# Eight-batch cross-attention layer: stacks of the first two head groups loaded ahead of the second batch's inputs and the constants, with 40 idle matmuls

## What was changed

The constants (seven rows broadcast over the partitions, and three columns) and the second batch's inputs are issued behind the stacks of groups 0 and 1 in iteration -1. The row that V needs has a semaphore of its own; waits for the other nine constants move to the engines' iteration 1. Before iteration -1's round 2, TensorE runs 40 matmuls of 512 columns into a bank that isn't read.

```diff
--- before.py
+++ after.py
@@ -168,6 +168,7 @@
 }
 
 WARM_UP = 12
+KEEP_WARM = 40
 PV_TILES = {"pv13": (1, 3), "pv2": (2,), "pv0": (0,)}
 BANKS = 3
 UNITS = ["n0", "n1", "n2", "n3", "n4", "n5", "n6", "n7", "n8", "n9"]
@@ -317,7 +318,7 @@
 
         weight_loaded = [sem(f"weight_loaded{i}") for i in range(len(WEIGHTS))]
         const_loaded = sem("const_loaded")
-        bias_loaded = sem("bias_loaded")
+        bias_loaded, bv_loaded = sem("bias_loaded"), sem("bv_loaded")
         consts_built = sem("consts_built")
         weight_hi, weight_lo, ff_weight_lo = sem("weight_hi"), sem("weight_lo"), sem("ff_weight_lo")
         ones_built = sem("ones_built")
@@ -435,18 +436,23 @@
                     sp.dma_start(col[:], vec.rearrange("(k p) -> p k", p=P)).then_inc(bias_loaded, 16)
                 for i, dram in ((2, Wv), (3, Wo), (4, W1), (5, W2)):
                     load_weight(i, dram)
-                for col, vec in ((g1_col, ln1_g), (b1n_col, ln1_b), (b1_col, b1)):
-                    sp.dma_start(col[:], vec.rearrange("(k p) -> p k", p=P)).then_inc(const_loaded, 16)
-            for row, vec in ((bv_row[:], bv), (bo_row[:], bo), (g1_row[:], ln1_g), (b1n_row, ln1_b), (b2_row[:], b2),
-                             (g2_row[:], ln2_g), (b2n_row[:], ln2_b)):
-                sp.dma_start(row, vec.rearrange("(o n) -> o n", o=1).broadcast_to([P, D])).then_inc(const_loaded, 16)
+
+            def load_constants():
+                sp.dma_start(bv_row[:], bv.rearrange("(o n) -> o n", o=1).broadcast_to([P, D])).then_inc(bv_loaded, 16)
+                for row, vec in ((bo_row[:], bo), (g1_row[:], ln1_g), (b1n_row, ln1_b),
+                                 (b2_row[:], b2), (g2_row[:], ln2_g), (b2n_row[:], ln2_b)):
+                    sp.dma_start(row, vec.rearrange("(o n) -> o n", o=1).broadcast_to([P, D]))\
+                      .then_inc(const_loaded, 16)
+                with nc.allow_non_contiguous_dma(reason="a few hundred biases and gains, one per partition"):
+                    for col, vec in ((g1_col, ln1_g), (b1n_col, ln1_b), (b1_col, b1)):
+                        sp.dma_start(col[:], vec.rearrange("(k p) -> p k", p=P)).then_inc(const_loaded, 16)
 
             def iteration(it, rep):
                 for r in range(GROUPS):
                     n = 4 * it + r
 
                     off, g = (0, 3) if r == 0 else (1, r - 1)
-                    if live(rep, off) and r != 1:
+                    if live(rep, off) and r != 1 and (rep, r) != (-1, 2):
                         after(sp, st_full, SLOTS * n)
                         sp.sem_inc(sp_passed)
                         load_stack(it + off, g)
@@ -459,7 +465,14 @@
                         elif live(rep, -2):
                             wait_released(sp, it, rep, round_of(rep, "z3"), "z3")
                         sp.dma_start(y_of(rep, -1)[:], x_rows[it - 1]).then_inc(res_loaded, 16)
-                    if r == 1 and live(rep, 2):
+                    if r == 1 and rep == -1:
+                        load_stack(0, 0)
+                        load_stack(0, 1)
+                        sp.wait_ge(x_lo, 1)
+                        sp.wait_ge(c_lo, 1)
+                        load_inputs(1)
+                        load_constants()
+                    if r == 1 and live(rep, 2) and rep >= 0:
                         if live(rep, 1):
                             sp.wait_ge(x_lo, it + 2)
                             sp.wait_ge(c_lo, it + 2)
@@ -469,7 +482,7 @@
                             sp.wait_ge(z_ready, 2 * (it - 2) + u + 1)
                             sp.dma_start(out_rows[it - 2][:, 2 * u:2 * u + 2, :], z[:, 2 * u:2 * u + 2, :])\
                               .then_inc(stored, 16)
-                    if live(rep, off) and r == 1:
+                    if live(rep, off) and r == 1 and rep >= 0:
                         after(sp, st_full, SLOTS * n)
                         sp.sem_inc(sp_passed)
                         load_stack(it + off, g)
@@ -565,9 +578,8 @@
                                             ALU.add).then_inc(y_ready, 1)
 
             def iteration(it, rep):
-                if rep == 0:
-                    pool.wait_ge(const_loaded, 16 * 10)
-
+                if rep == 1:
+                    pool.wait_ge(const_loaded, 16 * 9)
                     nc.gpsimd.tensor_tensor(b2_row[:], b2_row[:], b1n_row, ALU.add).then_inc(consts_built, 1)
                 for r in range(GROUPS):
                     for s in range(SLOTS):
@@ -664,6 +676,8 @@
                 nc.scalar.activation(part[:, 1, c, :], rest[:, j % 2, :], ACT.Copy).then_inc(qk_mid, 1)
 
             def iteration(it, rep):
+                if rep == 1:
+                    act.wait_ge(const_loaded, 16 * 9)
                 for r in range(GROUPS):
                     n = 4 * it + r
                     for s in range(SLOTS):
@@ -688,7 +702,6 @@
                             split_weights(i)
                         act.wait_ge(weight_lo, WEIGHTS_BY_DVE)
                         act.wait_ge(ff_weight_lo, 1)
-                        act.wait_ge(const_loaded, 16 * 10)
 
             high_part(0, c_loaded, c_T, c_in, c_hi)
             split_weights(0)
@@ -787,7 +800,7 @@
                                                    ALU.add, ALU.subtract).then_inc(free, 1)
                 elif name[0] == "V":
                     if rep == 0:
-                        dve.wait_ge(const_loaded, 16 * 10)
+                        dve.wait_ge(bv_loaded, 16)
                         dve.wait_ge(v_cleared, 2)
                     after(dve, pv_done, 16 * it)
                     for i in range(2):
@@ -993,6 +1006,10 @@
 
             def iteration(it, rep):
                 for r in range(GROUPS):
+                    if (rep, r) == (-1, 2):
+                        for _ in range(KEEP_WARM):
+                            nc.tensor.matmul(scores_T[:, 0, :], ident_b[:],
+                                             k_part[:, 0, 0, :], start=True, stop=True)
                     for s in range(SLOTS):
                         if live(rep, 0):
                             scores_for_exp(it, rep, r, s)
```

## The program it belongs to

```python
def _L0_xattn_ref(query, key, values, Wq, bq, Wk, bk, Wv, bv, Wo, bo, ln1_g, ln1_b, W1, b1, W2, b2, ln2_g, ln2_b, mask):
    # query (8, 512, 256) = x; key = values = ctx_1024; 16 heads of 16; mask = 0
    q = (query @ Wq + bq).reshape(b, s, N_HEADS, D_K).transpose(0, 2, 1, 3)
    k = (key @ Wk + bk).reshape(b, s, N_HEADS, D_K).transpose(0, 2, 1, 3)
    v = (values @ Wv + bv).reshape(b, s, N_HEADS, D_K).transpose(0, 2, 1, 3)
    scores = jnp.einsum('bhqd,bhkd->bhqk', q, k) / jnp.sqrt(jnp.float32(D_K))
    allowed = j < i + mask
    scores = jnp.where(allowed, scores, NEG_INF)
    attn = jax.nn.softmax(scores, axis=-1)
    if mask == 0:
        attn = attn.at[:, :, 0, :].set(0.0)
    ctx = jnp.einsum('bhqk,bhkd->bhqd', attn, v)
    ctx = ctx.transpose(0, 2, 1, 3).reshape(b, s, d)
    attn_out = ctx @ Wo + bo
    x = layer_norm(query + attn_out, ln1_g, ln1_b)
    ffn = jax.nn.relu(x @ W1 + b1) @ W2 + b2
    out = layer_norm(x + ffn, ln2_g, ln2_b)
    return out
```

## The kernel as it stood

| what | us |
|---|---|
| median of three runs | 685.82 (682.01 to 687.1) |
| the profiled execution (time and span) | 682.0 |
| TensorE / VectorE / ScalarE / GpSimd busy | 606.1 / 480.7 / 371.1 / 297.6 |
| TensorE's wait for the first stack | 16.73, until 33.59 |
| granted TensorE clock at 8 to 17, 17 to 33.5, 33.5 to 50, 58 to 66 us | 1.00, 0.61, 0.50, 1.00 of full speed |
| share of the DMA engines' time at 8 to 17, 17 to 33.5, 33.5 to 42 us | 0.96, 0.56, 0.62 |

### Profiler output for the unedited kernel

One profiled execution on the slowest core, in us unless ns is written; L12 is line 12 of the kernel. 1 busy time (PEld: TensorE's weight loads), 2 busy tenths in 40 slices (PEclk: granted clock), 3 DMA queues, 4 the chain that ended last, 5 costly groups with the idle time before them and its releaser, 6 DMA issues.

```text
span 682.0 us, 13092 instructions
## 1 busy us (share of the span) xinstructions
PE 606.1 (89%) x4396; PEld 409.4 (60%) x4396; DVE 480.7 (70%) x1031; ACT 371.1 (54%) x647; POOL 297.6 (44%) x295
## 2 busy tenths in 40 slices
PE   5089889999999899989999899989999898897495
PEld 3026446656765577557775576556765574566475
DVE  3186767976788769975797768976797767655545
ACT  4305656675477635674477635675377534672150
POOL 5712426432472437542471437443472326245402
PEclk9658989999999999998999999999999998999679
DMA  8552543531345221630335220730324221000000
GB/s 256 152 95 47 132 72 78 117 60 29 52 128 86 48 43 38 159 64 13 61 121 81 46 46 32 163 60 12 76 58 69 48 48 62 33 1 16 16 1 32
DMA packets 38991, 46.92 MB, mean 69 GB/s; under 512 B 11168, under 2 KB 22304, under 8 KB 38944
## 3 DMA queue, kind: packets, MB, share of 16 engines
q1 hardware_dynamic: 38944, 46.31, 32.2%
HBM read 16.65 MB, written 4.19 MB: 31 GB/s over the span
## 4 chain that ended last, share of the span: by engine, by line
PE 66%; DVE 14%; SPq 10%; issue 4%; ACT 3%; POOL 1%; DMA 1%; DVEq 0%; POOLq 0%; ACTq 0%
PE scratch L861 35%; PE o_ps L928 9%; PE scores_T L911 8%; PE scores L883 7%; SPq L415 7%; DVE hid_lo L772 4%; PE scratch L935 3%; PE scores L893 3%; DVE maxima L719 2%; DVE x_T_lo L772 1%; DVE stat L736 1%; DVE y L819 1%; ACT x_T_hi L658 1%; SPq L442 1%; SPq L439 1%
## 5 line engine op out<-in xcount | busy, mean ns | idle before, releaser
L619 ACT ACTIVATE probs<-scores_T 128x512 f32<-128x512 f32 x320 | 185.8, 596 | 150.1 <-PE scores_T L911 149.2
L883 PE MATMUL scores<-qk_stack 96*128 96x384 bf16 (+3 forms) x512 | 127.2, 314 | 41.1 <-DMA qk_stack<-qk_part 18.3
L504 POOL TENSOR_SCALAR_AFFINE_SELECT probs<-probs 128x512 f32<-128x512 f32 x128 | 83.4, 662 | 165.3 <-ACT probs L619 164.9
L911 PE MATMUL scores_T<-qk_stack 98*128 98x384 bf16 (+3 forms) x512 | 123.7, 305 | 3.9 <-DMA qk_stack<-shift 3.0
L713 DVE TENSOR_REDUCE maxima<-scores 128x1 f32<-128x512 f32 x128 | 84.9, 681 | 30.7 <-PE scores L893 30.0
L520 POOL TENSOR_TENSOR rstd<-ve,minus_half 128x1 f32<-128x1 f32 (+1 forms) x48 | 29.7, 620 | 154.2 <-DVE ve L745 129.0
L772 DVE TENSOR_TENSOR hid_lo<-whole,hid_hi 128x512 fp32r<-128x512 f32 x64 | 68.7, 1082 | 38.0 <-ACT hid_hi L658 38.0
L883 PEld LDWEIGHTS scores<-qk_stack 96*128 96x128 bf16 x512 | 43.6, 99 | 78.6 <-DVE maxima L719 22.9
L928 PE MATMUL o_ps<-probs,v_aug 128*32 128x512 f32 (+3 forms) x1024 | 90.3, 449 | 0.1
L893 PE MATMUL scores<-mask,ident_b 128*128 128x256 bf16 (+1 forms) x320 | 83.7, 262 | 0.0
L911 PEld LDWEIGHTS scores_T<-qk_stack 98*128 98x128 bf16 x512 | 41.2, 98 | 68.2 <-issue 32.4
(11 more groups left out here) (126 smaller groups left out, 1185.7 us busy)
## 6 DMA issues: line engine op xcount, KB each, us to landing
qk_stack<-qk_part SPq DMA_DIRECT2D x384, 64.0 KB, 2.4
c_in<-in_ctx_T_dram SPq DMA_DIRECT2D x8, 512.0 KB, 4.9
x_in<-in_x_T_dram SPq DMA_DIRECT2D x8, 512.0 KB, 3.9
out_dram<-z SPq DMA_DIRECT2D x16, 256.0 KB, 3.0
y<-in_x_dram SPq DMA_DIRECT2D x7, 512.0 KB, 3.6
probs<-in_L_xattn_W_dram SPq DMA_DIRECT2D x1, 1024.0 KB, 8.6
v_aug<-in_L_xattn_W_dram SPq DMA_DIRECT2D x1, 1024.0 KB, 10.9
qk_stack<-shift SPq DMA_DIRECT2D x64, 4.0 KB, 1.7
```

Of the source, the lines that this page charges most:

```text
L504: nc.gpsimd.affine_select(out=part, in_=part, compare_op=ALU.is_gt, fill=0.0, base=0, pattern=[[0, GH], [1, P]], channel_multiplier=-1).th ...
L619: nc.scalar.activation(dst, bank, ACT.Exp, scale=SCALE).then_inc(exp_done, 1)
L883: nc.tensor.matmul(bank[:, at:at + w], q_stack[0:STACK, g, h, P * qt:P * qt + P], k_stack[0:STACK, g, h, 0:w], start=(at == 0), stop=False)
L911: last = nc.tensor.matmul(bank[:, at:at + S - P * kt], k_stack[0:SHIFTED, r, h, P * kt:P * kt + P], q_stack[0:SHIFTED, r, h, P * kt:S], st ...
```

## On the chip

The kernel needs nearly the same time, 0.48% more.

The changed kernel takes 688.5 us (median; 684.72 to 692.92) against 685.78 of the kernel before (682.0 to 688.27): ratio 1.0048, 95% interval [1.0028, 1.0068], so some 3 us longer. The profiled execution of the changed kernel took 690.76 us, its span is 689.0; the profiled one of the kernel before has a span of 682.0. The two traces thus lie 7.0 us apart, more than the medians: the traced execution of the kernel before was quicker than its median, that of the changed kernel slower. Where I compare the traces, the 7.0 us are what has to be accounted for.

The account below looks back on a forecast made before the run. Bound by what the Sync engine has issued: stacks 0 and 1, inputs and constants until 41 to 42 us, twelve stacks until 49 or 50, plus queueing; shift at 49 to 54 against 48.37. Predicted 688.0 us, range 683.0 to 693.0.

Parts of the forecast that it names:

- The earlier start of the maxima: TensorE, before the first shift: maxima begin some 8 us earlier, two groups done at about 42 us, no gain on the path.
- The price of the queue: Sync engine's queue: inputs about 2 us, constants at least 4.3, put before group 2's stacks; shift issued at 49 to 54.
- something like 4.7 us: Group 2's stacks: added for queueing behind 1.9 MB, taken from 36 transfers' excess over three times 7.69 us.
- The idle matmuls: TensorE, before the maxima: 40 take about 9 us at doubled clock, maxima run at higher clock, low again by the shift.
- The opposite outcome: Queue without stalls, TensorE keeping its clock: saves about 2 us of cold products; shift at 47, end about 682 us.
- my 2 to 3 us: Whole kernel: the end expected 2 to 3 us later, from the later shift and TensorE back at the low clock.

## Looking back

### Why the prediction was right, and what it had missed

The main cause: the change puts two inputs and ten constants, 7 us of the Sync engine's queue, between the stacks of groups 1 and 2, and the first shift, on which everything afterwards hangs, stands behind group 2's stacks. It was issued at 54.79 us instead of 48.37, and the first exponential score came at 57.25 instead of 50.85; from there both traces run to the end in the same time, 631.75 and 631.15 us. With the constants alone put back ahead of the stacks, the shift was issued at 44.32 us and the kernel took 681.1 us instead of 688.5. In seven of the eight traces, whatever the order of the queue and with or without the idle matmuls, the end comes 633.6 to 635.7 us after the issue of the first shift. The measured outcome, a ratio of 1.0048 [1.0028, 1.0068], is this cost less what the move also freed, as the last two points say.

- **The earlier start of the maxima is no gain.** I had forecast a start some 8 us earlier and an end at about 42, followed by a wait. The trace: start at 26.61 instead of 33.59 us, done at 45.1, and a wait of 12.11 us for the shift in place of 1.29.
- **The price of the queue.** I had the stacks of groups 0 and 1 through at 34.5; they began 1.3 us later than forecast, took 16.58 us instead of 15.4, and were through at 36.96. I had put inputs and constants at 6 to 7 us: they took from 36.96 to 44.01, 1.2 for the inputs (I had said 2) and 5.9 for the constants. I had also written that before the change both were issued while TensorE computed: that holds for most of the constants, but the inputs went out at 18.07 and 18.49, after its products were done at 16.86. I had added something like 4.7 us because group 2's stacks queue behind 1.9 MB: these took 10.74 us, and 7.59 with the constants ahead, so 3.15. With the two inputs alone, 1 MB, in front of them they took no longer than the undisturbed 7.69, so it was not volume as such; whether the rows or the columns of the constants cost the 3.15, no run separates. I had the shift between 49 and 54; it was at 54.79 in the profiled execution, and at 51.01 in one without the idle matmuls.
- **The idle matmuls.** I had put 40 of them at about 9 us (8.81 measured) and expected TensorE back at the low clock when the shift comes, as it was. But I had also expected the maxima of both groups at the higher clock, and there I was wrong. Granted at the full level during the 40, the clock lasted for four more instructions; a wait of 2.62 us for the second half of group 0's stack followed, and then matmuls of 512 columns took 0.61 us instead of 0.38. That it fell at this wait is particular to this trace: with the constants put back ahead, and with inputs and constants moved behind the shift, waits of 3.03 and 2.63 us at the same place were followed by matmuls of 0.39 us, and the low level came at most 2.6 us later. In every trace most of the maxima ran at the low level. Without the 40 the kernel measured 1.0039 [1.0015, 1.0064] against 1.0048 with them: no difference that shows.
- **The opposite outcome** needed a queue that takes the inputs and constants without stalls and a clock that lasts through the wait. Group 2's stacks lost 3.15 us behind them, and the granted clock was 0.50 when the shift came.
- **What I had missed.** I took the 4.7 us by which the 36 stacks exceeded three times 7.69 for plain volume queued ahead of them. It is not the volume, it is the order: with only the seven broadcast rows of the constants issued ahead of the three columns, the kernel before took 681.02 us (ratio 0.9944 [0.9924, 0.9964]) and its 36 stacks 23.16 us instead of 27.79. The columns are 1,536 elements of 4 bytes; with them ahead, 0.23 to 0.27 of the DMA engines' time was used between 18 and 26 us, with them behind the rows 0.94 to 1.02.
- **How the sum comes out.** With the queue's order undone but the rows first, the kernel ran at 0.9927 [0.9898, 0.9956]. From there to the changed kernel's 1.0048 it is 1.2%, about 8 us, for having inputs and constants between the stacks. With all transfers exactly as before and only idle matmuls and moved waits kept, the ratio was 1.0023 [1.0, 1.0046]. So the kernel before carried a loss of 4 to 5 us from its columns (ratios 0.9944 and 0.9927 without it); the change takes these out of the stacks' way at the start and puts 8 us in their way later, and about 3 us remain. That my 2 to 3 us met the 2.7 us between the medians is in part luck: I knew nothing of the loss from the columns, and the one pair of traces that shows the shift has it 6.4 us later, above what I had forecast (0.6 to 5.6). If a median execution, too, ends some 634 us after its shift, its shift moved by about 2.7 us, which lies within; that is an estimate, and no trace of a median execution of either kernel shows it.

What it is in the columns that holds back the rows and inputs behind them stays open. Their own elements were not in the way: in the trace of the kernel before, 1,612 packets under 512 bytes moved from 14 to 17 us and 84 in the 9 us after that, and the low share, between 18 and 26 us, comes when they are through, while the second batch's inputs, issued at 18.07 and 18.49, take 11.9 and 13.9 us to land. The trace gives the mean share of the 16 engines alone; which of them were busy no run shows.

One more part of the 7.0 us between the two traces looks like chance. In the changed kernel's traced execution TensorE fell to the low level in the projections (granted clock 0.62 between 8 and 17 us, 1.00 in that of before), and the stacks could begin at 20.38 us. Two more traces, one without the idle matmuls and one with inputs and constants moved behind the shift, have the same queue up to there; both were granted 1.00 in that stretch and began the stacks at 18.34 and 18.65. Before the change such a fall would hardly have shown, since the Sync engine was busy with inputs until 20.5.

### What to carry to other kernels

In a queue that issues in order, moving a transfer behind another one shifts the price to whatever stands next: follow every later entry up to the one that the critical path waits for, and count the free time in which the moved transfers were issued before. Moving the same inputs and constants behind the shift only made group 3's stacks late (ratio 1.0028). And when a queue takes longer than its transfers do undisturbed, look at the DMA engines' busy share before blaming volume: here the order of ten small loads, which cost nothing to swap, was worth 0.56%, about as much as the whole change lost.

### What the hardware showed that I had not expected

Three loads of 6 KB in all (1,536 elements of 4 bytes), ahead of 1.9 MB of rows and inputs, brought the DMA engines' mean busy share down to about 0.25 for 8 us, after their own elements had moved, and 36 later stack transfers from 23.16 to 27.79 us of issue time; the same loads behind the rows cost nothing that shows. And 8.8 us of TensorE at the full clock did little for what came after: matmuls ran at the low level right after a wait of 2.62 us in one trace, and within 2.6 us of the end of such a wait (3.03 and 2.63 us) in two others.
